# A recurrence on tables with its order and half sums shared out anew, and a mixer that loads its context turned

## What was changed

In the recurrence GpSimd makes two tables ahead, `by_sum` (keys times doubled value sums) and `by_value` (keys times values), in room that the sixth block uses later. VectorE then has two reductions straight from the state, without the product row between them; `h2` moves to ScalarE, which also makes `hk`, and `mm` is formed from that and the whole of `quad`. In steps with little work (`summed_ahead`) the sum for the next step is made at the end of the step before, and the quadratic term early; in the others VectorE sums a share of the rows (`halved` gives GpSimd's share) straight from `prod`, and the rest from `parts`. `prod` has two buffers. ScalarE's `var_eps` comes ahead of its root. In the mixer the context also comes from an input that lies turned in memory, TensorE no longer turns it, ScalarE copies half as much per tile, the gate logits go behind the score product on TensorE and ScalarE, and VectorE's statistics are laid between its other work, its second add ahead of its second norm.

```diff
+def two(t):
+
+    g = t.c // 2
+    return (g if t.static else t.j * 4 + g), g % 2, (g // 2 + 1 if t.static else t.j * 2 + (g // 2 + 1))
...
+        by_sum, by_value = (tables[:, at:at + S * (S + 1)].rearrange("p (t s) -> p t s", s=S + 1) for at in (0, S * (S + 1)))
...
+        def summed_ahead(t):
+            return (S - 1 - t) * ((t + 1) // 2) < 270
+
+        def halved(t):
+            rows = S - 2 - t
+            work = rows * (t // 2 + 1)
+            return rows if work < 330 else int(rows * (1.95 - 0.00222 * work) / (0.00344 * work))
+
+        table_rows = {0: (1, 2), 1: (3,), 2: (4,), 3: (5,), 4: (6,), 5: (7,)}
...
+            def make_tables(j):
+                rows, n = slice(8 * j, 8 * j + 8), 8 * j + 8
+                pool.tensor_tensor(by_sum[:, rows, 0:n], g[:, rows, KK:KK + n], sv2[:, 0:n].unsqueeze(1).to_broadcast([P, 8, n]), ALU.mult)\
+                    .then_inc(tabled, 1)
+                pool.tensor_tensor(by_value[:, rows, 0:n], g[:, rows, KK:KK + n], g[:, rows, VV:VV + n], ALU.mult).then_inc(tabled, 1)
+
+            pool.wait_ge(rows_back, ROWS_BACK)
+            pool.wait_ge(doubled, 2)
+            make_tables(0)
             for t in range(S - 2):
                 half, rest = t // 2 + 1, S - 2 - t
-                pr = prod[:, 0:rest * 2 * half].rearrange("p (a b) -> p a b", b=2 * half)
+                pr = prod[:, t % 2, 0:rest * 2 * half].rearrange("p (a b) -> p a b", b=2 * half)
+                some = halved(t)
                 pool.wait_ge(weights_ready, t + 1)
-                if t:
-                    pool.wait_ge(sums_ready, t)
+                if t > 1:
+                    pool.wait_ge(common_ready, t - 1)
                 pool.tensor_tensor(pr, g[:, later(t), KK + 1:KK + 1 + 2 * half],
                                    cv[:, t % 2, 0:2 * half].unsqueeze(1).to_broadcast([P, rest, 2 * half]), ALU.mult).then_inc(multiplied, 1)
                 pool.wait_ge(multiplied, t + 1)
-                if t > 1:
-                    pool.wait_ge(common_ready, t - 1)
-                pool.tensor_tensor(parts[:, (t + 1) % 2, 0:rest * half].rearrange("p (a b) -> p a b", b=half), pr[:, :, 0:half], pr[:, :, half:2 * half],
-                                   ALU.add).then_inc(sums_ready, 1)
+                pool.tensor_tensor(parts[:, (t + 1) % 2, 0:some * half].rearrange("p (a b) -> p a b", b=half), pr[:, 0:some, 0:half],
+                                   pr[:, 0:some, half:2 * half], ALU.add).then_inc(sums_ready, 1)
+                for j in table_rows.get(t, ()):
+                    make_tables(j)
...
             for t in range(S):
-                act.wait_ge(root_asked, t + 1)
-                act.activation(fresh[:, t:t + 1], v["r2c"], ACT.Sqrt, bias=g[:, t, VV + 1 + t:VV + 2 + t]).then_inc(root_ready, 1)
                 if t:
                     act.wait_ge(kept, 2 * t - 1)
                     act.activation(v["var_eps"], v["rho2"], ACT.Identity, scale=-LN_EPS, bias=v["one_eps"]).then_inc(kept, 1)
+                act.wait_ge(root_asked, t + 1)
+                act.activation(fresh[:, t:t + 1], v["r2c"], ACT.Sqrt, bias=g[:, t, VV + 1 + t:VV + 2 + t]).then_inc(root_ready, 1)
+                act.wait_ge(root_ready, 2 * t + 1)
+                if t:
+                    act.wait_ge(cross_set, t)
+                act.activation(v["h2"], fresh[:, t:t + 1], ACT.Identity, scale=dd[:, t:t + 1], bias=v["cross2"]).then_inc(h2_ready, 1)
+                act.wait_ge(h2_ready, t + 1)
+                if t:
                     act.wait_ge(kept, 2 * t)
-                act.wait_ge(root_ready, 2 * t + 1)
-                act.wait_ge(h2_ready, t + 1)
                 act.activation(v["sigma"], v["h2"], ACT.Sqrt, scale=fresh[:, t:t + 1], bias=v["var_eps"]).then_inc(root_ready, 1)
                 if t < S - 2:
                     act.activation(square[:, (t + 1) % 2, later(t)], g[:, later(t), KK + 2 + t], ACT.Square,
                                    scale=v_len[:, t + 1:t + 2]).then_inc(squares, 1)
+                if t < S - 1:
+                    act.wait_ge(h_set, t + 1)
+                    act.mul(v["hk"], v["h"], g[:, t + 1, KK:KK + 1]).then_inc(hk_ready, 1)
...
+            def add_up(t):
+                half, some = (t + 1) // 2, halved(t - 1)
+                middle = t + 1 + some
+                if middle < S:
+                    dve.wait_ge(multiplied, t)
+                    dve.tensor_reduce(common[:, middle:S], prod[:, (t + 1) % 2, some * 2 * half:(S - 1 - t) * 2 * half]
+                                      .rearrange("p (a b) -> p a b", b=2 * half), AX, ALU.add)
+                dve.wait_ge(sums_ready, t)
+                dve.tensor_reduce(common[:, t + 1:middle], parts[:, t % 2, 0:some * half].rearrange("p (a b) -> p a b", b=half), AX,
+                                  ALU.add).then_inc(common_ready, 1)
+
+            def weigh_past(t):
+                rows = slice(t + 1, S)
+                dve.wait_ge(common_ready, t)
+                return put(stt(out=past[:, rows], in0=common[:, rows], scalar=v["rho"], in1=g[:, rows, KK + t + 1], op0=ALU.mult, op1=ALU.mult))
+
+            past_ready = 0
             for t in range(S):
                 nx = t + 1
                 col = slice(t, t + 1)
                 ncol = slice(nx, nx + 1)
                 c_t = fresh[:, col]
                 dve.wait_ge(root_ready, 2 * t + 1)
-                need(cross_ready)
-                ts(v["h2"], c_t, dd[:, col], v["cross2"], ALU.mult, ALU.add).then_inc(h2_ready, 1)
                 need(last_scaled)
+                if t:
+                    dve.wait_ge(cross_set, t)
                 appended = put(dve.tensor_copy(state[:, nx:nx + 1], c_t))
-                need(last_scaled)
                 moved = put(stt(out=state[:, 0:1], in0=p_n[:, col], scalar=c_t, in1=state[:, 0:1], op0=ALU.mult, op1=ALU.add))
                 if t == S - 1:
                     break
                 rest = slice(nx, S)
-                need(appended)
-                stt(out=cv[:, t % 2, 0:nx], in0=state[:, 1:nx + 1], scalar=2.0, in1=g[:, nx, VV + 1:VV + 1 + nx],
-                    op0=ALU.mult, op1=ALU.mult).then_inc(weights_ready, 1)
+                ahead = t == 0 or summed_ahead(t)
+
+                def new_length():
+                    if t:
+                        need(past_ready)
+                    dve.wait_ge(squares, t + 2)
+                    return put(stt(out=z[:, rest], in0=square[:, t % 2, rest], scalar=c_t, in1=past[:, rest], op0=ALU.mult, op1=ALU.add))
+
+                def quadratic():
+                    if t:
+                        dve.wait_ge(quad_scaled, t)
+                    need(z_ready)
+                    stt(out=quad[:, rest], in0=z[:, rest], scalar=c_t, in1=quad_kept[:, rest], op0=ALU.mult, op1=ALU.add).then_inc(quad_ready, 1)
+
+                def weights():
+                    need(appended)
+                    stt(out=cv[:, t % 2, 0:nx], in0=state[:, 1:nx + 1], scalar=2.0, in1=g[:, nx, VV + 1:VV + 1 + nx],
+                        op0=ALU.mult, op1=ALU.mult).then_inc(weights_ready, 1)
+
+                if ahead:
+                    z_ready = new_length()
+                else:
+                    weights()
                 need(moved)
-                row_ready = put(tt(row[:, 0:nx + 1], state[:, 0:nx + 1], g[:, nx, KK:KK + nx + 1], ALU.mult))
-                if t:
-                    dve.wait_ge(sums_ready, t)
-                    dve.tensor_reduce(common[:, rest], parts[:, t % 2, 0:(S - nx) * ((t + 1) // 2)].rearrange("p (a b) -> p a b", b=(t + 1) // 2), AX,
-                                      ALU.add).then_inc(common_ready, 1)
-                need(row_ready)
-                h = put(ttr(out=junk[:, 1, 0:nx + 1], in0=row[:, 0:nx + 1], in1=sv2[:, 0:nx + 1], scale=1.0, scalar=0.0,
-                            op0=ALU.mult, op1=ALU.add, accum_out=v["h"]))
-                if t:
-                    dve.wait_ge(common_ready, t)
-                    past_ready = put(stt(out=past[:, rest], in0=common[:, rest], scalar=v["rho"], in1=g[:, rest, KK + nx],
-                                         op0=ALU.mult, op1=ALU.mult))
-                kv = put(ttr(out=junk[:, 2, 0:nx + 1], in0=row[:, 0:nx + 1], in1=g[:, nx, VV:VV + nx + 1], scale=-2.0, scalar=0.0,
+                dve.wait_ge(tabled, 2 * (nx // 8 + 1))
+                ttr(out=junk[:, 1, 0:nx + 1], in0=state[:, 0:nx + 1], in1=by_sum[:, nx, 0:nx + 1], scale=1.0, scalar=0.0,
+                    op0=ALU.mult, op1=ALU.add, accum_out=v["h"]).then_inc(h_set, 1)
+                if ahead:
+                    weights()
+                    quadratic()
+                else:
+                    add_up(t)
+                kv = put(ttr(out=junk[:, 2, 0:nx + 1], in0=state[:, 0:nx + 1], in1=by_value[:, nx, 0:nx + 1], scale=-2.0, scalar=0.0,
                              op0=ALU.mult, op1=ALU.add, accum_out=v["kv_neg2"]))
-                if t:
-                    dve.wait_ge(quad_scaled, t)
```

(116 more changed lines are left out.)

## What the kernel has to compute

```python
def step(M, kv):                      # the fourth, over t = 0..63
    k_t, v_t = kv
    v_pred = jnp.einsum('bf,bfd->bd', k_t, M)
    surprise = jnp.linalg.norm(v_t - v_pred, axis=-1, keepdims=True)
    delta = k_t[:, :, None] * v_t[:, None, :]
    M = M + eta_c[None, :, None] * surprise[:, :, None] * delta
    return (_ln2(M), None)
M, _ = jax.lax.scan(step, M0, (kT, vT))
mem_out = jnp.einsum('btf,bfd->btd', q, M)
output = x + jnp.einsum('btd,ed->bte', mem_out, Wout)
...
h = jnp.einsum('eth,efh->etf', x, w1)  # the fifth, w1 = w2 = the context
g = jax.nn.gelu(h, approximate=True)
out = jnp.einsum('etf,efh->eth', g, w2)
```

## The kernel as it stood

| what | value |
|---|---|
| time, median of 3 runs | 1858.02 us (1854.99 to 1859.0) |
| profiled execution | 1852.98 us |
| its span | 1851.2 us |
| busy in the span | PE 1318.1, DVE 1316.2, POOL 1107.5, ACT 1101.1 us |
| recurrence, first to last reciprocal of a step | 1209.0 to 1413.6 us, 63 of them |
| VectorE, 1230 to 1260 us | 26.56 of 30 us busy |
| TensorE, 1230 to 1260 us | idle |
| TensorE and VectorE, 1460 to 1500 us (mixer) | 35.27 and 29.89 of 40 us busy |

### Profiler output for the unedited kernel

One profiled execution on the slowest core, in us unless ns is written; L12 is line 12 of the kernel. 1 busy time (PEld: TensorE's weight loads), 2 busy tenths in 40 slices (PEclk: granted clock), 3 DMA queues, 4 the chain that ended last, 5 costly groups with the idle time before them and its releaser, 6 DMA issues. The chain is left out here.

```text
span 1851.2 us, 59518 instructions
## 1 busy us (share of the span) xinstructions
PE 1318.1 (71%) x18195; PEld 1068.4 (58%) x18196; DVE 1316.2 (71%) x4876; ACT 1101.1 (59%) x3183; POOL 1107.5 (60%) x1567
## 2 busy tenths in 40 slices
PE   6799997799979948999830999700002887859991
PEld 4577675577767737999730677500001675649991
DVE  5699998589999964444625666488886677655675
ACT  4577775588867736777632555455454565536674
POOL 3877777233336866777772444248973454877663
PEclk9999999799999978999975999855555999979995
DMA  2344444322213313333525354400000422222344
GB/s 80 86 109 114 109 113 104 118 57 59 57 48 77 87 56 87 91 98 109 153 90 162 67 108 95 80 1 1 1 1 23 162 73 64 79 70 85 90 119 121
DMA packets 208125, 152.80 MB, mean 83 GB/s; under 512 B 27120, under 2 KB 195440, under 8 KB 207600
## 3 DMA queue, kind: packets, MB, share of 16 engines
q1 hardware_dynamic: 194664, 123.56, 25.9%
q0 software_dynamic: 13312, 27.49, 4.5%
HBM read 76.24 MB, written 65.14 MB: 76 GB/s over the span
## 5 line engine op out<-in xcount | busy, mean ns | idle before, releaser
L1115 POOL DMA_INDIRECT expert_outputs<-ffn_run_y_all,ffn_run_ids x224 | 218.0, 973 | 87.1 <-issue 47.3
L1145 PE MATMUL ffn_run_up_ps<-ffn_run_xt,ffn_run_w_now 128*128 128x128 f32 x1792 | 248.4, 283 | 25.7 <-ACT ffn_run_w_now L1182 13.4
L1145 PEld LDWEIGHTS ffn_run_up_ps<-ffn_run_xt,ffn_run_w_now 128*128 128x128 f32 x1792 | 223.6, 196 | 38.2 <-ACT ffn_run_xt L1181 26.3
L863 POOL DMA_INDIRECT tokens_by_expert<-ffn_x_all,ffn_dest x192 | 190.2, 991 | 53.2 <-issue 49.8
L1154 PE MATMUL ffn_run_y_ps<-ffn_weights,ffn_run_h 128*128 x1216 | 173.2, 276 | 0.7 <-DVE ffn_run_y_all L1290 0.5
L1891 PE MATMUL mixer_m_ps<-mixer_mine,mem_state_coef 128*64 128x64 f32 x4 | 0.5, 334 | 228.0 <-DVE mixer_off_in L2028 228.0
L1154 PEld LDWEIGHTS ffn_run_y_ps<-ffn_weights,ffn_run_h 128*128 128x128 f32 x1216 | 154.6, 193 | 1.1 <-issue 1.1
L407 POOL TENSOR_TENSOR cross_k_ex<-cross_kt,k_pack 128x256 f32<-128x256 f32 x128 | 77.1, 621 | 124.2 <-ACT cross_kt L618 124.2
L1182 ACT COPY ffn_run_w_now<-ffn_weights 128x512 f32 x224 | 139.5, 623 | 0.1
L1636 POOL TENSOR_TENSOR recur_prod<-ffn_weights,recur_cv 128x124 f32<-128x124 f32 (+46 forms) x62 | 95.2, 1535 | 68.3 <-DVE recur_cv L1724 66.1
L1891 PEld LDWEIGHTS mixer_m_ps<-mixer_mine,mem_state_coef 128*64 128x64 f32 x4 | 0.3, 205 | 228.1 <-DVE mixer_ones L2026 228.1
(11 more groups left out here) (334 smaller groups left out, 4656.5 us busy)
## 6 DMA issues: line engine op xcount, KB each, us to landing
ffn_run_x<-tokens_by_expert SPq DMA_DIRECT2D x56, 260.0 KB
tokens_by_expert<-fill_zeros SPq DMA_DIRECT2D x32, 292.5 KB, 2.8
ffn_run_yg<-expert_outputs SPq DMA_DIRECT2D x16, 512.0 KB, 4.2
memory_rows<-products_row SPq DMA_DIRECT2D x15, 390.0 KB, 10.1
ffn_weights<-memory_rows SPq DMA_DIRECT2D x15, 390.0 KB
tokens_by_expert<-fill_zeros SPq DMA_DIRECT2D x32, 162.5 KB, 2.6
ffn_weights<-in_pack_ffn SPq DMA_DIRECT2D x1, 4112.0 KB, 14.1
self_turned<-in_x_turned SPq DMA_DIRECT2D x64, 64.0 KB, 1.8
```

Of the source, the lines that this page charges most:

```text
L863: pool.indirect_dma_start(xs[h], bass.IndirectOffsetOnAxis(ap=self.dest[:, r, t:t + 1], axis=0), self.x_all[:, t, :], None)\
L1115: pool.indirect_dma_start(ys, bass.IndirectOffsetOnAxis(ap=ids[:, t:t + 1], axis=0), y_all[:, t, :], None)\
L1145: mm = nc.tensor.matmul(up_ps[t.slot(2)][:, c * P:(c + 1) * P], w_now[:, t.slot(2), c * P:(c + 1) * P], xt[:, t.slot(2), :], start=True, s ...
```

## Expected

It took VectorE's own order to bound the recurrence and TensorE's wait at the gate logits to cost the mixer time. From 1858 us, 8 and 15 us less gave 1835 us, 8 times in 10 between 1817 and 1850 us.

## Timing with the edit

The kernel now needs 1.1% less time.

The kernel takes 1836.67 us in the median (1833.82 to 1840.19) against 1857.12 us of before: a ratio of 0.9891, 95% interval 0.9866 to 0.9916, some 20 us faster. The forecast time, 1835 us, lies beside it, but the two stages share the gain in another way than forecast. In the profiled executions the mixer, from the first norm of its first tile to that of its last, fell from 189.1 to 170.0 us, while the recurrence, from the first to the last reciprocal, rose from 204.6 to 208.0 us. The profiled run of before took 1852.98 us, less than each of the four timed ones, and that of after 1839.23 us, so the spans are only 13.7 us apart.

A forecast was written before the change was run, and what follows sets the result against it.

The forecast's parts named there:

- The step that the logits cost: Mixer: TensorE's weight load for the gate logits waits 0.70 us a step; moving them and one turning fewer saves 0.35 to 0.4 us.
- the first 32 tiles: Mixer: 0.35 to 0.4 us less a step over these tiles, from the logits moved back and one turning fewer.
- half the rate: Mixer while routing runs, after the first 32 tiles: half of the 0.35 to 0.4 us saved a step.
- The mixer was forecast at 15 us less: Whole mixer stage: 15 us less, its saving reaching the end in full.
- the last 20 tiles would give nothing: End of the mixer: no gain, since GpSimd is 17.28 of 20 us busy there.
- The recurrence, forecast at 8 us less: Whole recurrence: 10 us less in the steps that sum ahead, some 2 us spent on tables, middle about unchanged.
- I expect these steps within 0.15 us of before on either side: Recurrence, the 44 steps that don't sum ahead: each stays within 0.15 us of its earlier length.
- 0.45 us saved: Recurrence, each step: VectorE loses h2, the product row and mm_kept, put at 0.45 us together.
- 0.3 us of larger sums: Recurrence, 44 other steps: VectorE takes over part of the half sums, adding 0.3 us at the peak.
- 0.1 us of waiting for quad: Recurrence, 44 other steps: mm now waits for the whole of quad, about 0.1 us.
- The steps that sum ahead: Recurrence, some 19 steps: the wait for the root is filled, about 3.06 us a step becomes 2.5 us, 10 us less.
- 2 us for the tables: Recurrence: making the tables costs some 2 us.

## Afterwards

### Why the forecast time was right and its parts were not

**What made the kernel faster is the mixer, and in it three things whose shares overlap: taking back any one of them loses half of the gain or more.** The forecast was 1835 us and the time 1836.67 us, 20 us under before. With the new mixer and the old recurrence the kernel took 1833.82 us. In the mixer, 23 steady steps went from 2.69 to 2.22 us each. With the gate logits put back ahead of the other products alone they took 2.50 us each and the kernel 1846.52 us; with VectorE's old order alone 2.65 us and 1857.77 us, the whole gain gone; with the context turned by TensorE alone 2.64 us and 1851.76 us. The three losses, 10, 21 and 15 us, add up to more than twice the gain. As the traces of these runs read, a step had several rings of waits (chains of waits that close on themselves from one step to the next) of nearly one length, and the longest sets the pace. Before, the weight load for the gate logits waited 0.70 us a step for the turned tile's copy, and all products behind it with it. With VectorE's old order alone, the norm waits for a root that GpSimd can only take after VectorE's last statistics, and TensorE's turning for the norm, 0.62 us a step. With the context turned by TensorE alone, the turning needs the context's load two steps early, and waits for it, which no step of before did between 1460 and 1500 us. What any one of the three would have given alone on the kernel of before was not run.

**The step that the logits cost: right in kind.** The prediction read the wait of 0.70 us per step and expected 0.35 to 0.4 us less a step from moving the logits and dropping a turning. Measured: 0.47 us less in the 23 steady steps, but only together with VectorE's new order. The wait is gone. A matmul with its inputs ready stood behind one without: before, the out product started at 1474.92 us, behind both passes of the logits' product (1474.68 and 1474.81 us), though ScalarE had copied its input by 1474.04 us. The Trainium skill, "PSUM — Partial Sum Buffer", section Engine vs sequencer instructions, states that "MATMULs start and complete in program order". By these starts, the trace agrees.

**What it left out of the mixer.** It gave VectorE's new order in the mixer no term and didn't name it. Without that order there's no gain at all (1857.77 us). It priced the loaded turned context as one turning less of TensorE. Put back by themselves, a turning and the wide copy made the kernel 1840.69 us, 4 us more, with intervals that overlap; the context turned by TensorE cost 15 us, because TensorE then also waited for the context's load at every group of four tiles, 5.3 us in 15 steps. And it left out the start of the stage, where the gain of the first twelve steps went into a longer stall behind the weights' load (36.88 us before, 37.07 us after). So the first 32 tiles gave 8.3 us (88.3 to 80.0 us) where 11 to 13 us were forecast, the next twelve steps 5.8 us where half the rate makes some 2 us, and the last 20 steps 5.0 us. The mixer was forecast at 15 us less and gave 19 us.

**That the last 20 tiles would give nothing: right for most steps, not for the sum.** Most steps there take 2.73 us after, where they had taken 2.65 to 2.84 us, with GpSimd's scatters between. The 5.0 us that these 20 gave (59.8 to 54.9 us) came from a few single steps and from the last three.

**The recurrence, forecast at 8 us less, took 3.4 us more: wrong.** The failed step is "I expect these steps within 0.15 us of before on either side" for the middle. Its own terms, 0.45 us saved against 0.3 us of larger sums and 0.1 us of waiting for quad, came near to nothing; measured, the 43 steps from the 11th to the 53rd took 153.8 instead of 146.0 us, 0.18 us more each. The 0.3 us of larger sums is borne out: with all half sums back on GpSimd a step at the peak took 3.51 instead of 3.82 us. What was mis-sized is what waiting costs against the saving. With all half sums back, the 43 steps took 145.7 us: the three instructions that VectorE lost are paid back in full. The starts in the trace show by what, though no run takes these waits out: results just written are now read by the next instruction (from quad, a row of 35 or so values, to mm, one value made from it, 0.36 us instead of 0.18 us; from the weighted past to its reader 0.32 us, where an instruction that didn't read it had followed after 0.19 us), and the forecast had 0.1 us for all of that. VectorE's share of the half sums costs the rest, 8.1 us. The share relieved an engine that was the bound in four steps only, by under 1 us in sum: at the peak GpSimd fell from 27.96 to 22.04 us busy of 30, and with all sums back GpSimd was 28.29 us busy and the kernel took 1831.18 us (ratio 0.9862, 0.9843 to 0.988). That interval overlaps the one of after, 0.9866 to 0.9916, so the 8.1 us rest on the profiles: 199.9 us for the recurrence, and 208.0 to 208.1 us in all five that have the share.

What the two engines pay for an element: one that GpSimd adds saves VectorE one in its reduction, at some 1.1 ns (an estimate from 0.66 us for 490 elements and 0.75 us for 570). GpSimd's own price is about 2.13 ns an element (1020 in 2.17 us). The Trainium skill, "GPSIMD Engine Reference", section 3.1 Elementwise — side-by-side cycle accounting, gives about 2.6 cycles an element for a two-input fp32 operation on GpSimd, and for an add of 2048 values 1.96 times VectorE's time. At the 1.2 GHz that it reckons with, 2.6 cycles are 2.17 ns, an estimate from the page; the trace's 2.13 ns agrees. Twice the time on an engine with slack is still free, and half of it on the engine that is the bound is not.

**The steps that sum ahead: right in kind, too large in size.** Forecast were 10 us less in 19 steps, less 2 us for the tables. The last ten gave 3.5 us. The first ten gave 1.0 us. The trace puts that down to the tables, which take 11.6 us of GpSimd's time and stand in its queue ahead of the products: the seventh step took 4.38 us instead of 3.15, with VectorE waiting 1.49 us for GpSimd. No run moved the tables.

So the time came out within 2 us of the forecast by luck. An error of 11 us in the recurrence, and 1.8 us more ahead of the first reciprocal in the profile (1210.8 against 1209.0 us), were set off by 4 us more in the mixer and by what the profiles and the medians differ by (13.7 us between the profiled spans, 20 us between the medians). The number was right, its sum was not.

### What to carry to other kernels

In a software pipeline over several engines, look for every ring of waits and not only for the longest: a change is worth the distance to the next one. So the worth of a part depends on which others are in; here three parts, each taken back alone, lost 46 us together out of a gain of 20 us. Before work moves from one engine to another, ask which of the two has slack at that step; here GpSimd lost 6 us of busy time in 30 and the steps grew by 0.2 to 0.3 us each. A load's lead is part of an instruction's price: of the 9.6 us that the dropped turning gave in 23 steps, 3.0 us were the work itself, and 6.6 us came from letting the load arrive two steps later.

### What the runs showed of the hardware

A dependent pair on VectorE is dear beside its instructions. In the recurrence an instruction starts some 0.13 us behind a one-element neighbour where it needs nothing from it (u to the scaling of the state, 0.14 us from 1310.26 to 1310.40 us, which doesn't read u), and 0.33 us where it reads what the one ahead has just written (mm at 1309.93 to u at 1310.26 us). From quad, 34 elements, to mm it is 0.35 us. Taking out three instructions of 0.1 to 0.2 us each, one of which had lain between such a pair, left the middle steps as long as they were, 145.7 us in 43 steps against 146.0 us, once the half sums were all GpSimd's again.
